# One slot fewer with an odd loop end, and routing weights scaled on ScalarE, in a gated attention and expert kernel

## The chip, the cores and the metric

The kernel runs on 1 core of one Trainium2 chip. The metric is the device time of one execution in microseconds, as the median of several runs. Before the change that median is 1625.39 us over 3 runs, which spread from 1623.1 to 1625.71 us.

## What is computed

The reference takes x and a context of shape (8, 512, 1024). It has two halves, each added to x behind a tanh gate:

```
x = x + tanh(g_xattn[0]) * mixing(ctx, ctx, layernorm(x), ssm_kernel, D)    # 64 heads of 8, causal long convolution
x = x + tanh(g_ffn[0])   * experts(layernorm(x), G, gate_w, up_w, down_w, lora_A, lora_B)
```

Only the second half touches the change. For each of 4096 tokens (rows of 1024 numbers) it forms softmax scores over 8 experts and keeps the two best. An expert is a gated product, silu(x gate_w) * (x up_w), of width 128, followed by a product with down_w back to 1024. Each token's result is the sum of its two experts' outputs, weighted with their scores, plus a low-rank part (lora_A, lora_B) weighted in the same way.

## The kernel before, in words

The work has four stages, one after the other, each in blocks that end with a barrier of all engines.

**Mixing** (`attend`, up to about 1019 us) computes the first half, writes x and the normalised rows to DRAM, and leaves the router logits and low-rank products of all tokens in the tile `lr`.

**Routing** (`route_tokens`, line 817) decides which token goes where. The 8192 pairs of a token and a chosen expert are sorted by expert into *slots* of 128 rows, and each expert's share is rounded up to whole slots. `SLOTS` (line 61) is 2 * 4096 / 128 + 8 = 72. VectorE runs a long chain of short instructions in which each waits for the one before (`link`, line 875). It ends its first part with the sums of the chosen experts (line 920, named "chosen") and the masked weights `wt` of the low-rank part (line 922, named "weights"). Then line 925 multiplies the two top scores of each token, `top`, with the gate `gt` into `keep.w`, in two instructions of 128 x 32; these values are used in the last stage alone. Then come: a memset of `cum` (line 927), a wait for the counts that TensorE forms in PSUM (`cnt_done`, set by line 1019), a rounding of the counts to slots (lines 929 to 931), eight additions for the running sum (line 933), and the place of each pair (lines 935 to 945). Line 948 (`is_slot`) and line 953 (`is_row`) compare places with slot and row numbers over large tiles. Lines 959 to 964 fill the table of which expert each slot belongs to. Lines 890 (helper `low`) subtract pieces of the transposed low-rank product. Line 968 casts the token number of every row of every slot, `token`, from PSUM.

Beside it, GpSimd multiplies `lr` by `wt` (line 987, 128 x 4096, released by "weights"), forms `slot_number` in four instructions (line 994), and after `token` issues the gathers of the first rows (line 812). ScalarE does an exponential, two casts and the tanh `gt` (lines 974 to 977), and then waits for the first transposes of TensorE (line 980). TensorE counts (lines 1008 to 1019), transposes `lr` (line 1025, after line 987) and multiplies `is_row` with `slot_number` (line 1037, 64 products that wait for lines 994 and 953).

**Experts on slots** (`experts_on_slots`, line 1043) runs over the slots in a software pipeline with two buffers. For slot k TensorE transposes the rows of slot k+1 (line 1192), multiplies slot k with the gate and up weights in 24 products (lines 1204 to 1206), multiplies slot k-1 with the down weights in 6 products (lines 1218 to 1220) and transposes the gated result (line 1227). ScalarE and VectorE cast and subtract (lines 1117, 1153, 1125, 1166, 1129, 1170) and copy the result of slot k-1 out of PSUM into `made` (lines 1135 and 1160, half each). GpSimd stores `made` to DRAM (line 1095) and gathers the rows of slot k+3 (line 812). The SP queue loads the next experts' weights (line 774) and, at line 800, tiles of x for the last stage. On TensorE, ScalarE and VectorE slots 0 and 1 are written out, slots 2 to 69 are a loop of 34 turns with two slots each, and slots 70 and 71 are written out again. At the end GpSimd waits for all stores (line 1109).

**Combining** (`combine`, line 1264) goes through 32 tiles of 128 tokens: TensorE forms the low-rank part (lines 1326 to 1328), GpSimd gathers each token's two expert rows (line 1299), VectorE adds all up with the weights `keep.w` (lines 1310, 1314), and SP stores the result (line 1289).

Of the kernel before, what the change touches and what calls it, by code (L numbers as in the profile page):

```python
# [22 lines left out]
F32R = mybir.dt.float32r  # L23
ALU = mybir.AluOpType
# [3 lines left out]
P = 128  # L28
# [5 lines left out]
NT = CH // CT  # L34
# [17 lines left out]
E, F, R = 8, 128, 16  # L52
# [4 lines left out]
TOKENS = NT * P  # L57
GT = 4
NB = 24
LANDED = 32 * NT // E  # L60
SLOTS = 2 * TOKENS // P + E


def view(ap, dims, shift=0):
# [4 lines left out]
class Constants:  # L69


    def __init__(self, nc, ctx, g_xattn, g_ffn, ident, order, utri, ones, iota, grid, number):
        sb = lambda n, s: ctx.enter_context(nc.sbuf_tensor("const_" + n, s, F32))
        self.g_xattn, self.g_ffn = sb("g_xattn", [P, 1]), sb("g_ffn", [P, 1])
        self.ident, self.utri, self.ones = sb("ident", [P, P]), sb("utri", [P, P]), sb("ones", [P, P])
        self.order = sb("order", [P, E])
        self.iota = sb("iota", [P, P])
        self.grid = sb("grid", [P, SLOTS])
        self.number = sb("number", [P, NT])
        self.first = [(self.ident, ident), (self.g_xattn, g_xattn)]  # L80
        self.later = [(self.g_ffn, g_ffn), (self.order, order), (self.utri, utri), (self.ones, ones), (self.iota, iota),
                      (self.grid, grid), (self.number, number)]
# [663 lines left out]
class Chosen:  # L746


    def __init__(self, nc, ctx):
        sb = lambda n, s, dt=F32: ctx.enter_context(nc.sbuf_tensor(n, s, dt))  # L750
        self.lt_hi = sb("lt_hi", [P, TOKENS], F32R)
        self.lt_lo = sb("lt_lo", [P, TOKENS], F32R)
        self.row = sb("row", [P, 2, NT], mybir.dt.uint32)
        self.w = sb("wsel", [P, 2, NT])
        self.token = sb("token", [P, SLOTS], mybir.dt.uint32)
        self.table = sb("table", [P, 2, SLOTS], mybir.dt.int32)
        self.ends = sb("ends", [P, E], mybir.dt.int32)


# [57 lines left out]
def route_tokens(nc, keep, weights, rows, lr, constants, normed_d, whi_d, wlo_d):  # L817

    ctx = ExitStack()
    with ctx:  # L820
        sb = lambda n, s, dt=F32: ctx.enter_context(nc.sbuf_tensor(n, s, dt))
# [5 lines left out]
        order, iota, grid, number = constants.order, constants.iota, constants.grid, constants.number  # L827
# [9 lines left out]
        place, slot_i, row_i = sb("place", [P, 2, NT]), sb("slot_i", [P, 2, NT], I32), sb("row_i", [P, 2, NT], I32)  # L837
        slot_f, row_f = sb("slot_f", [P, 2, NT]), sb("row_f", [P, 2, NT])
        is_row = sb("is_row", [P, 2, NT, P], F32R)
        is_slot = sb("is_slot", [P, 2, NT, SLOTS])  # L840
        groups = sb("groups", [P, NT // GT, E], F32R)
        slot_number = sb("slot_number", [P, 2, NT, SLOTS], F32R)
        ended = sb("ended", [P, SLOTS, E])
        expert = sb("expert", [P, SLOTS])
        CNT, IDX = ps("CNT", [P, HALF]), ps("IDX", [P, HALF])
        TOT = CNT[:, NT * E:(NT + 1) * E]
        LT = [ps(f"LT{p}", [P, L]) for p in range(3)]
# [14 lines left out]
        with nc.Block() as block:  # L862
# [8 lines left out]
            def _(eng):  # L871
# [3 lines left out]
                def link(ins, name=None):  # L875

                    n[0] += 1
                    at[name] = n[0]
                    ins.then_inc(rt, 1)
                    eng.wait_ge(rt, n[0])  # L880

                def step(ins, name):

                    n[0] += 1
                    at[name] = n[0]
                    ins.then_inc(rt, 1)
# [31 lines left out]
                with nc.allow_low_precision("counts up to 32 are exact"):  # L918
# [2 lines left out]
                eng.wait_ge(misc, 3)  # L921
                link(V.scalar_tensor_tensor(out=wt[:], in0=chosen[:].bitcast(F32), scalar=gt[:, 0:1], in1=sc[:],
                                            op0=ALU.mult, op1=ALU.mult), "weights")
                for c in range(2):
                    V.tensor_scalar(keep.w[:, c, :], top[c][:], gt[:, 0:1], None, ALU.mult)

                link(V.memset(cum[:], 0.0))
                eng.wait_ge(cnt_done, 1)
                link(V.tensor_scalar(nti[:], TOT, float(P - 1), float(P), ALU.add, ALU.max))
# [15 lines left out]
                link(V.tensor_copy(slot_f[:], slot_i[:]))  # L945

                for c in range(2):
                    step(V.tensor_tensor(is_slot[:, c], slot_f[:, c, :].rearrange("p (t o) -> p t o", o=1).to_broadcast([P, NT, SLOTS]),
                                         grid[:].rearrange("p (o s) -> p o s", o=1).to_broadcast([P, NT, SLOTS]), ALU.is_equal),
                         "slot%d" % c)  # L950
                    for half in range(2):
                        part = slice(half * NT // 2, (half + 1) * NT // 2)
                        step(V.tensor_tensor(is_row[:, c, part],
                                             row_f[:, c, part].rearrange("p (t o) -> p t o", o=1).to_broadcast([P, NT // 2, P]),
                                             iota[:].rearrange("p (o n) -> p o n", o=1).to_broadcast([P, NT // 2, P]),
                                             ALU.is_equal), "row%d%d" % (c, half))
                low(0)

                link(V.tensor_tensor(ended[:], grid[:].rearrange("p (s o) -> p s o", o=1).to_broadcast([P, SLOTS, E]),
                                     end.rearrange("p (o e) -> p o e", o=1).to_broadcast([P, SLOTS, E]), ALU.is_ge))  # L960
                link(V.tensor_reduce(expert[:], ended[:], AX.X, ALU.add))
                link(V.tensor_scalar(keep.table[:, 0, :], expert[:], float(E - 1), None, ALU.min))
                link(V.tensor_scalar(keep.table[:, 1, :], keep.table[:, 0, :], 1, None, ALU.bitwise_and))
# [1 line left out]
                low(1)  # L965
                low(2)
                eng.wait_ge(idx_done, 1)
                V.tensor_copy(keep.token[:], IDX[:, 0:SLOTS]).then_inc(token_done, 1)
                low(3)

            @block.scalar
            def _(eng):
                eng.wait_ge(rt, at["logits"])
                nc.scalar.activation(sc[:], sc[:], ACT.Exp).then_inc(ex_done, 1)
                nc.scalar.copy(utri_r[:], utri[:]).then_inc(misc, 1)
                nc.scalar.copy(ones_r[:], ones[:]).then_inc(misc, 1)
                nc.scalar.activation(gt[:], gate[:], ACT.Tanh).then_inc(misc, 1)
                for g in range(LG):
                    eng.wait_ge(lt_done, g + 1)
                    nc.scalar.copy(keep.lt_hi[:, L * g:L * (g + 1)], LT[g % 3][:]).then_inc(lthi_done, 1)  # L980

            @block.gpsimd
            def _(eng):

                eng.wait_ge(rt, at["weights"])
                lora = lr[:, :, 0:ER].rearrange("p t (e r) -> p t e r", e=E)
                nc.gpsimd.tensor_tensor(lora, lora, wt[:].rearrange("p t (e o) -> p t e o", o=1).to_broadcast([P, NT, E, R]),
                                        ALU.mult).then_inc(lw_done, 1)
                for c in range(2):

                    eng.wait_ge(rt, at["slot%d" % c])
                    for half in range(2):
                        part = slice(half * NT // 2, (half + 1) * NT // 2)
                        nc.gpsimd.tensor_tensor(slot_number[:, c, part], is_slot[:, c, part],
                                                number[:, part].rearrange("p (t o) -> p t o", o=1).to_broadcast([P, NT // 2, SLOTS]),
                                                ALU.mult).then_inc(num_done, 1)

                eng.wait_ge(token_done, 1)
                for k in range(2):
                    rows.gather(eng, keep, normed_d, k)  # L1000

            @block.tensor
            def _(eng):
# [28 lines left out]
                for c in range(2):  # L1032
                    for half in range(2):
                        eng.wait_ge(num_done, 2 * c + half + 1)
                        eng.wait_ge(rt, at["row%d%d" % (c, half)])
                        for t in range(half * NT // 2, (half + 1) * NT // 2):
                            mm = nc.tensor.matmul(IDX[:, 0:SLOTS], is_row[:, c, t, :], slot_number[:, c, t, :],
                                                  start=c == 0 and t == 0, stop=c == 1 and t == NT - 1)
                mm.then_inc(idx_done, 1)
                turn(3)  # L1040
# [2 lines left out]
def experts_on_slots(nc, keep, constants, weights, rows, base, x1_d, lb_d, whi_d, wlo_d, normed_d, made_d):  # L1043

    ctx = ExitStack()
    with ctx:
# [27 lines left out]
        with nc.Block() as block:  # L1074
# [15 lines left out]
            def _(eng):  # L1090
# [15 lines left out]
                        store(k - 1)  # L1106
                store(SLOTS - 1)
                for p in range(2):
                    eng.wait_ge(made_out[p], 16 * (SLOTS // 2))

            @block.scalar
            def _(eng):
# [26 lines left out]
                nc.scalar.copy(base.lb_hi[:], base.lb[:]).then_inc(base.lb_high, 1)  # L1139
                slot(0, 0, first=True)  # L1140
                slot(1, 1)
                with eng.Fori(1, SLOTS // 2 - 1) as j:
                    for p in range(2):
                        slot(2 * j + p, p)
                slot(SLOTS - 2, 0)
                slot(SLOTS - 1, 1, last=True)
                copy_out(SLOTS - 1, 1)

            @block.vector
            def _(eng):  # L1150
# [24 lines left out]
                eng.wait_ge(base.lb_high, 1)  # L1175
                nc.vector.tensor_tensor(base.lb_lo[:], base.lb[:], base.lb_hi[:].bitcast(F32), ALU.subtract)
                slot(1, 1)
                with eng.Fori(1, SLOTS // 2 - 1) as j:
                    for p in range(2):
                        slot(2 * j + p, p)  # L1180
                slot(SLOTS - 2, 0)
                slot(SLOTS - 1, 1, last=True)
                copy_out(SLOTS - 1, 1)

            @block.tensor
            def _(eng):
# [66 lines left out]
                transposes(0, 0)  # L1253
                slot(0, 0, first=True)
                slot(1, 1)
                with eng.Fori(1, SLOTS // 2 - 1) as j:
                    for p in range(2):
                        slot(2 * j + p, p)
                slot(SLOTS - 2, 0)
                slot(SLOTS - 1, 1, last=True)  # L1260
                second_product(SLOTS - 1, 1, eng.snap(parity[1], min_val=0, max_val=1))


def combine(nc, keep, base, x1_d, made_d, out_d):
# [129 lines left out]
```

## Time and profile before

| What | Value |
|---|---|
| Median of 3 runs | 1625.39 us (1623.1 to 1625.71) |
| Time of the profiled execution | 1624.56 us |
| Its span, first to last instruction | 1622.7 us |
| Mean granted clock of TensorE | 0.947 of full speed |
| TensorE matmul busy | 1457.9 us, 90% |
| TensorE weight load busy | 1393.6 us, 86% |
| VectorE busy | 1251.0 us, 77% |
| GpSimd busy | 1072.0 us, 66% |
| ScalarE busy | 760.1 us, 47% |

The profiled execution took 1624.56 us as a run and 1622.7 us between its first and last instruction, so 1.86 us lie around the span. The stages stand at about 0 to 1019 us (mixing), 1019 to 1076 us (routing), 1076 to 1475 us (experts) and 1475 us to the end (combining). Busy time is a sum over the whole span. What an edit is worth is to be read in its own stage.

### The profile page before, as it was taken

To read this page: it belongs to the slowest core of one execution; us is meant where nothing else is said; L and a number is where in the kernel's file an instruction comes from. 1 tells how busy PE (TensorE), PEld (TensorE's weight loads), DVE (VectorE), ACT (ScalarE), POOL (GpSimd) and SP (SyncE) were. 2 spreads that over 40 slices of the span, in tenths; PEclk is the share of its full clock that TensorE was granted. 3 is DMA by queue.
4 is the path that set the end of the run, shared out by engine and by line. 5 is a ranking of instruction groups with operands and counts; after the bars stand their busy time and mean duration, and the time that the engine had idled before them with its cause. 6 is when DMAs were issued, how large, how long until landed. Compare 5 with 4: busy or idle time off the path is not lost. (4 is left out here: it accounts for less than half of the span.)

```text
span 1622.7 us, 32674 instructions
## 1 busy us (share of the span) xinstructions
PE 1457.9 (90%) x10532; PEld 1393.6 (86%) x10533; DVE 1251.0 (77%) x1799; ACT 760.1 (47%) x1297; POOL 1072.0 (66%) x761
## 2 busy tenths in 40 slices
PE   3999999999999999999999997369999999995553
PEld 3999999999999999999999997369999989894331
DVE  3999999999999999999999996854444444444798
ACT  5555655655656656656656652123333333330000
POOL 6989889889889889889889881332322323224454
PEclk9999999999999999999999998569999999997577
DMA  6766766766766766766766761426888888867998
GB/s 199 212 200 212 224 198 211 225 202 206 228 191 215 230 200 204 226 198 209 233 198 202 231 197 75 156 79 219 300 301 311 302 292 299 278 232 259 404 379 343
DMA packets 119598, 376.40 MB, mean 232 GB/s; under 512 B 14032, under 2 KB 14544, under 8 KB 119568
## 3 DMA queue, kind: packets, MB, share of 16 engines
q1 hardware_dynamic: 89616, 266.96, 51.7%
q0 software_dynamic: 29952, 109.07, 19.1%
q8 instruction: 16, 0.26, 0.1%
q14 instruction: 14, 0.11, 0.0%
HBM read 261.74 MB, written 114.23 MB: 232 GB/s over the span
## 5 line engine op out<-in xcount | busy, mean ns | idle before, releaser
L527 DVE TENSOR_REDUCE oT<-z 128x128 f32<-128x1280 f32 x256 | 380.4, 1486 | 7.8
L628 PE MATMUL Y<-kvhi,t_hi 128*128 128x288 f32 x1280 | 381.7, 298 | 0.0
L629 PE MATMUL Y<-kvlo,t_hi 128*128 128x288 f32 x1280 | 378.0, 295 | 0.0
L630 PE MATMUL Y<-kvhi,t_lo 128*128 128x288 f32 x1280 | 377.3, 295 | 0.0
L302 POOL TENSOR_TENSOR kvlo<-kv,kvhi 128x1152 fp32r<-128x1152 f32 x128 | 340.7, 2684 | 0.0
L285 POOL TENSOR_TENSOR kv<-cT 128x768 f32<-128x768 f32 x128 | 238.2, 1861 | 9.0 <-DMA cT<-in_c 9.0
L629 PEld LDWEIGHTS Y<-kvlo,t_hi 128*128 128x128 f32 x1280 | 241.2, 188 | 0.0
L630 PEld LDWEIGHTS Y<-kvhi,t_lo 128*128 128x128 f32 x1280 | 241.1, 188 | 0.0
L628 PEld LDWEIGHTS Y<-kvhi,t_hi 128*128 128x128 f32 x1280 | 240.8, 188 | 0.0
L510 DVE TENSOR_TENSOR z<-Y,qT 128x512 f32<-128x512 f32 x256 | 177.1, 692 | 50.5 <-PE Y L630 41.8
L1095 POOL DMA_DIRECT2D made_rows<-made x72 | 41.0, 569 | 252.8 <-DVE made L1160 246.7
L1204 PE MATMUL GU<-wt_hi,xu_hi 128*128 x576 | 169.1, 294 | 0.0
L1205 PE MATMUL GU<-wt_hi,xu_lo 128*128 x576 | 163.1, 283 | 0.0
L1206 PE MATMUL GU<-wt_lo,xu_hi 128*128 x576 | 163.0, 283 | 0.0
L628 PE MATMUL Y<-kvhi,u_hi 128*128 128x288 f32 x512 | 155.3, 303 | 0.0
L296 POOL TENSOR_TENSOR diff<-kv 128x576 f32<-128x576 f32 x64 | 91.9, 1435 | 91.6 <-ACT kv L346 91.5
L630 PE MATMUL Y<-kvhi,u_lo 128*128 128x288 f32 x512 | 151.1, 295 | 0.0
L629 PE MATMUL Y<-kvlo,u_hi 128*128 128x288 f32 x512 | 150.8, 295 | 0.0
L1153 DVE TENSOR_TENSOR xu_lo<-XU,xu_hi 128x1024 fp32r<-128x1024 f32 x72 | 88.2, 1225 | 77.5 <-ACT xu_hi L1117 76.1
L357 ACT CAST kvhi<-kv 128x1152 fp32r<-128x1152 f32 x128 | 140.7, 1149 | 0.0
L513 DVE TENSOR_TENSOR z<-Y,qT 128x384 f32<-128x384 f32 x256 | 140.3, 548 | 0.0
L506 DVE TENSOR_TENSOR Y<-Y,common 128x576 f32<-128x576 f32 x128 | 97.6, 763 | 31.0 <-PE Y L630 31.0
(173 smaller groups left out, 3537.0 us busy)
## 6 DMA issues: line engine op xcount, KB each, us to landing
made_rows<-made POOLq DMA_DIRECT2D x72, 512.0 KB
cT<-in_c SPq DMA_DIRECT2D x32, 768.0 KB, 8.1
t_hi<-khi SPq DMA_DIRECT2D x64, 384.0 KB, 3.7
t_lo<-klo SPq DMA_DIRECT2D x64, 384.0 KB, 5.1
u_hi<-kshi SPq DMA_DIRECT2D x64, 320.0 KB, 5.9
u_lo<-kslo SPq DMA_DIRECT2D x64, 320.0 KB, 6.8
x_nat<-in_x SPq DMA_DIRECT2D x32, 512.0 KB, 4.1
x<-x_new SPq DMA_DIRECT2D x32, 512.0 KB, 4.9
```

Of the source, the lines that this page charges most:

```text
L285: nc.gpsimd.tensor_tensor(view(o, [[YC, NC // 2], [IB, ND - 1], [1, IB]], IB), view(cc, [[WR, NC // 2], [0, ND - 1], [1, IB]]), view(cc, [ ...
L302: nc.gpsimd.tensor_tensor(kvlo[h][:, c0:c0 + NC // 2, :], kv[:, c0:c0 + NC // 2, :], kvhi[h][:, c0:c0 + NC // 2, :].bitcast(F32), ALU.subt ...
L357: nc.scalar.copy(kvhi[h][:, c0:c0 + NC // 2, :], kv[:, c0:c0 + NC // 2, :]).then_inc(kvhi_done, 1)
L510: nc.vector.tensor_tensor(view(zz, [[ZC, 2], [2 * SK, ND], [2, IB]]), view(y, [[HALF, 2], [IB, ND], [1, IB]]), view(q, [[WR, 2], [0, ND], ...
L513: nc.vector.tensor_tensor(view(zz, [[ZC, 2], [2 * IB, ND - 1], [2, IB]], 1), view(y, [[HALF, 2], [IB, ND - 1], [1, IB]], IB), view(q, [[WR ...
L527: nc.vector.tensor_reduce(oT[p][:, 2 * r:2 * r + 2, h * IB:(h + 1) * IB], view(z[s][:], [[ZC, 2], [2, IB], [2 * IB, ZS], [1, 2]]), AX.XY, ...
L628: nc.tensor.matmul(out, w_hi[:, w], m_hi[:, c, :], start=start, stop=False)
L629: nc.tensor.matmul(out, w_hi[:, w], m_lo[:, c, :], start=False, stop=False)
L630: return nc.tensor.matmul(out, w_lo[:, w], m_hi[:, c, :], start=False, stop=stop)
L1204: nc.tensor.matmul(out, xt_hi[p][:, c, :], wh, start=c == 0, stop=False)
L1205: nc.tensor.matmul(out, xt_lo[p][:, c, :], wh, start=False, stop=False)
L1206: mm = nc.tensor.matmul(out, xt_hi[p][:, c, :], wl, start=False, stop=c == NC - 1)
```

## The change

It does four things.

- `SLOTS` is 71 instead of 72. A second constant `SG`, 72, keeps the width of all tables and of all routing instructions as it was.
- The three loops of the expert stage still cover slots 2 to 69; behind them stands slot 70 alone, in buffer 0, as the last one. Slot 71 is gone from all engines, with its gather and its store. The final waits for the stores count 36 stores for buffer 0 and 35 for buffer 1.
- The DRAM tensor of made rows has 71 slots instead of 72.
- The two multiplications of line 925 leave VectorE. ScalarE does them, with its `mul` of a tile by a per-partition scalar, after its tanh and a wait for "chosen".

```diff
-SLOTS = 2 * TOKENS // P + E
+SLOTS = 2 * TOKENS // P + E - 1
+SG = SLOTS + 1
...
-                for c in range(2):
-                    V.tensor_scalar(keep.w[:, c, :], top[c][:], gt[:, 0:1], None, ALU.mult)
-
                 link(V.memset(cum[:], 0.0))
...
                 nc.scalar.activation(gt[:], gate[:], ACT.Tanh).then_inc(misc, 1)
+                eng.wait_ge(rt, at["chosen"])
+                eng.wait_ge(misc, 3)
+                for c in range(2):
+                    nc.scalar.mul(keep.w[:, c, :], top[c][:], gt[:, 0:1])
                 for g in range(LG):
...
                 for p in range(2):
-                    eng.wait_ge(made_out[p], 16 * (SLOTS // 2))
+                    eng.wait_ge(made_out[p], 16 * ((SLOTS + 1 - p) // 2))
...
-                with eng.Fori(1, SLOTS // 2 - 1) as j:
+                with eng.Fori(1, SLOTS // 2) as j:
                     for p in range(2):
                         slot(2 * j + p, p)
-                slot(SLOTS - 2, 0)
-                slot(SLOTS - 1, 1, last=True)
-                copy_out(SLOTS - 1, 1)
+                slot(SLOTS - 1, 0, last=True)
+                copy_out(SLOTS - 1, 0)
```

The last hunk stands in the same form for ScalarE, VectorE and TensorE (there with `second_product` in place of `copy_out`). All other hunks put `SG` where `SLOTS` stood as a width.

## Rows read from the trace of the kernel before

**Rows 1.** Stretches of the span: length, busy time and count per engine, TensorE clock, DMA
```profile
1037.00:1069.00 32.00, 19.81 (x95) 19.15 (x95) 30.81 (x38) 2.94 (x3) 16.51 (x5) 0.55 0.01 3
...
1077.00:1088.00 11.00, 7.65 (x44) 7.11 (x45) 2.74 (x3) 4.66 (x6) 1.87 (x2) 0.67 0.48 144
...
1200.00:1330.00 130.00, 129.43 (x961) 120.80 (x960) 61.23 (x97) 50.09 (x97) 38.32 (x50) 1.00 0.89 303
...
1520.00:1570.00 50.00, 31.44 (x72) 19.56 (x72) 43.84 (x37) 0.00 (x0) 28.08 (x25) 0.61 1.00 383
```

**Rows 2.** The chain that ended last, by line, from the page
```profile
DMA pick<-made_rows,row 5%; DVE base L1314 1%; POOL pick L1299 1%; DVE wt_lo L1314 0%; DVE wt_hi L1314 0%; DVE lr L1314 0%; DVE slot_rows L1314 0%; POOLq L1280 0%; DVE lr L1310 0%; DVE base L1310 0%; DVE wt_hi L1310 0%; DVEq L1313 0%; ACTq L1280 0%
```

**Rows 3.** Timeline of VectorE in the routing: start us, length us, engine, line
```profile
1029.50 7.25 DVE L925 TENSOR_SCALAR wsel<-top,gt 128x32 f32<-128x32 f32 x1
...
1036.67 0.23 DVE L925 TENSOR_SCALAR wsel<-top,gt 128x32 f32<-128x32 f32 x1
...
1036.94 0.17 DVE L929 TENSOR_SCALAR nti<-CNT 128x8 int32<-128x8 f32 x1
1037.14 0.17 DVE L930 TENSOR_SCALAR nti<-nti 128x8 int32<-128x8 int32 x1
...
1037.56 1.52 DVE L933 TENSOR_TENSOR cum<-cum,nt 128x1 f32<-128x1 f32 x8
...
1042.60 2.56 DVE L948 TENSOR_TENSOR is_slot<-slot_f,const_grid 128x2304 f32<-128x2304 f32 x1
```

**Rows 4.** Timeline of GpSimd in the routing
```profile
1029.54 7.17 POOL L987 TENSOR_TENSOR lr<-lr,wt 128x4096 f32<-128x4096 f32 x1 [49.93 <-DVE wt L922]
...
1045.24 4.09 POOL L994 TENSOR_TENSOR slot_number<-is_slot,const_number 128x1152 fp32r<-128x1152 f32 x1 [8.53 <-DVE is_slot L948]
```

**Rows 5.** Timeline of VectorE, later in the routing
```profile
1045.08 2.28 DVE L953 TENSOR_TENSOR is_row<-row_f,const_iota 128x2048 fp32r<-128x2048 f32 x1
...
1047.28 4.20 DVE L953 TENSOR_TENSOR is_row<-row_f,const_iota 128x2048 fp32r<-128x2048 f32 x1
...
1062.12 1.21 DVE L890 TENSOR_TENSOR lt_lo<-LT,lt_hi 128x1024 fp32r<-128x1024 f32 x1
...
1068.41 0.22 DVE L968 CAST token<-IDX 128x72 uint32<-128x72 f32 x1
```

**Rows 6.** Groups of VectorE by form: busy us, mean ns of one
```profile
L943 DVE TENSOR_SCALAR slot_i<-slot_i 128x64 int32<-128x64 int32 x1 | 0.2, 186 | 0.0
```

**Rows 7.** Timeline of TensorE in the routing
```profile
1031.42 0.35 PE L1019 MATMUL CNT<-sums,ones_r 128*128 128x8 f32 x1
...
1064.22 3.63 PE L1037 MATMUL IDX<-slot_number,is_row 128*128 128x72 f32 x16 [0.50 <-POOL slot_number L994]
```

**Rows 8.** Groups of ScalarE by form
```profile
L346 ACT ACTIVATE kv<-cT 128x256 f32<-128x256 f32 x128 | 46.4, 412 | 0.0
```

**Rows 9.** Timeline of ScalarE in the routing
```profile
1038.77 1.01 ACT L980 CAST lt_hi<-LT 128x1024 fp32r<-128x1024 f32 x1 [17.14 <-PE LT L1025]
```

**Rows 10.** Timeline of ScalarE at the end of the experts: copies of slots 67, 68, 69 and 71
```profile
1450.25 0.59 ACT L1135 COPY made<-DD 128x512 f32<-128x512 f32 x1 [1.11 <-PE DD L1220]
...
1455.50 0.58 ACT L1135 COPY made<-DD 128x512 f32<-128x512 f32 x1 [1.19 <-PE DD L1220]
...
1460.68 0.58 ACT L1135 COPY made<-DD 128x512 f32<-128x512 f32 x1 [1.11 <-PE DD L1220]
...
1467.97 0.58 ACT L1135 COPY made<-DD 128x512 f32<-128x512 f32 x1 [2.16 <-PE DD L1220]
```

**Rows 11.** Timeline of the SP queue and of GpSimd around the stage's end
```profile
1422.82 10.97 SPq L800 DMA_DIRECT2D wt_lo<-x  x3
...
1475.90 0.99 POOL L1299 DMA_INDIRECT pick<-made_rows,row  x1 [6.17 <-ACTq L1280]
```

**Rows 12.** Timeline of TensorE in the experts: eight transposes, early and late
```profile
1081.59 1.94 PE L1192 MATMUL XU<-const_ident,slot_rows 128*128 128x128 f32 x8 [2.45 <-DVE xu_lo L1153]
...
1455.34 1.03 PE L1192 MATMUL XU<-const_ident,slot_rows 128*128 128x128 f32 x8
```

More of the change, by code:

```diff
@@ L77, in __init__ @@
         self.iota = sb("iota", [P, P])
-        self.grid = sb("grid", [P, SLOTS])
+        self.grid = sb("grid", [P, SG])
         self.number = sb("number", [P, NT])
@@ L754, in __init__ @@
         self.w = sb("wsel", [P, 2, NT])
-        self.token = sb("token", [P, SLOTS], mybir.dt.uint32)
-        self.table = sb("table", [P, 2, SLOTS], mybir.dt.int32)
+        self.token = sb("token", [P, SG], mybir.dt.uint32)
+        self.table = sb("table", [P, 2, SG], mybir.dt.int32)
         self.ends = sb("ends", [P, E], mybir.dt.int32)
@@ L839, in route_tokens @@
         is_row = sb("is_row", [P, 2, NT, P], F32R)
-        is_slot = sb("is_slot", [P, 2, NT, SLOTS])
+        is_slot = sb("is_slot", [P, 2, NT, SG])
         groups = sb("groups", [P, NT // GT, E], F32R)
-        slot_number = sb("slot_number", [P, 2, NT, SLOTS], F32R)
-        ended = sb("ended", [P, SLOTS, E])
-        expert = sb("expert", [P, SLOTS])
+        slot_number = sb("slot_number", [P, 2, NT, SG], F32R)
+        ended = sb("ended", [P, SG, E])
+        expert = sb("expert", [P, SG])
         CNT, IDX = ps("CNT", [P, HALF]), ps("IDX", [P, HALF])
@@ L947, in _ @@
                 for c in range(2):
-                    step(V.tensor_tensor(is_slot[:, c], slot_f[:, c, :].rearrange("p (t o) -> p t o", o=1).to_broadcast([P, NT, SLOTS]),
-                                         grid[:].rearrange("p (o s) -> p o s", o=1).to_broadcast([P, NT, SLOTS]), ALU.is_equal),
+                    step(V.tensor_tensor(is_slot[:, c], slot_f[:, c, :].rearrange("p (t o) -> p t o", o=1).to_broadcast([P, NT, SG]),
+                                         grid[:].rearrange("p (o s) -> p o s", o=1).to_broadcast([P, NT, SG]), ALU.is_equal),
                          "slot%d" % c)
@@ L957, in _ @@
                 low(0)
-                link(V.tensor_tensor(ended[:], grid[:].rearrange("p (s o) -> p s o", o=1).to_broadcast([P, SLOTS, E]),
-                                     end.rearrange("p (o e) -> p o e", o=1).to_broadcast([P, SLOTS, E]), ALU.is_ge))
+                link(V.tensor_tensor(ended[:], grid[:].rearrange("p (s o) -> p s o", o=1).to_broadcast([P, SG, E]),
+                                     end.rearrange("p (o e) -> p o e", o=1).to_broadcast([P, SG, E]), ALU.is_ge))
                 link(V.tensor_reduce(expert[:], ended[:], AX.X, ALU.add))
@@ L967, in _ @@
                 eng.wait_ge(idx_done, 1)
-                V.tensor_copy(keep.token[:], IDX[:, 0:SLOTS]).then_inc(token_done, 1)
+                V.tensor_copy(keep.token[:], IDX[:, 0:SG]).then_inc(token_done, 1)
                 low(3)
@@ L994, in _ @@
                         nc.gpsimd.tensor_tensor(slot_number[:, c, part], is_slot[:, c, part],
-                                                number[:, part].rearrange("p (t o) -> p t o", o=1).to_broadcast([P, NT // 2, SLOTS]),
+                                                number[:, part].rearrange("p (t o) -> p t o", o=1).to_broadcast([P, NT // 2, SG]),
                                                 ALU.mult).then_inc(num_done, 1)
@@ L1036, in _ @@
                         for t in range(half * NT // 2, (half + 1) * NT // 2):
-                            mm = nc.tensor.matmul(IDX[:, 0:SLOTS], is_row[:, c, t, :], slot_number[:, c, t, :],
+                            mm = nc.tensor.matmul(IDX[:, 0:SG], is_row[:, c, t, :], slot_number[:, c, t, :],
                                                   start=c == 0 and t == 0, stop=c == 1 and t == NT - 1)
@@ L1177, in _ @@
                 slot(1, 1)
-                with eng.Fori(1, SLOTS // 2 - 1) as j:
+                with eng.Fori(1, SLOTS // 2) as j:
                     for p in range(2):
                         slot(2 * j + p, p)
-                slot(SLOTS - 2, 0)
-                slot(SLOTS - 1, 1, last=True)
-                copy_out(SLOTS - 1, 1)
+                slot(SLOTS - 1, 0, last=True)
+                copy_out(SLOTS - 1, 0)
             @block.tensor
@@ L1255, in _ @@
                 slot(1, 1)
-                with eng.Fori(1, SLOTS // 2 - 1) as j:
+                with eng.Fori(1, SLOTS // 2) as j:
                     for p in range(2):
                         slot(2 * j + p, p)
-                slot(SLOTS - 2, 0)
-                slot(SLOTS - 1, 1, last=True)
-                second_product(SLOTS - 1, 1, eng.snap(parity[1], min_val=0, max_val=1))
+                slot(SLOTS - 1, 0, last=True)
+                second_product(SLOTS - 1, 0, eng.snap(parity[0], min_val=0, max_val=1))
 def combine(nc, keep, base, x1_d, made_d, out_d):
@@ L1383 @@
         "iota": np.ascontiguousarray(np.broadcast_to(np.arange(P, dtype=np.float32), (P, P))),
-        "grid": np.ascontiguousarray(np.broadcast_to(np.arange(SLOTS, dtype=np.float32), (P, SLOTS))),
+        "grid": np.ascontiguousarray(np.broadcast_to(np.arange(SG, dtype=np.float32), (P, SG))),
         "number": np.ascontiguousarray(np.arange(TOKENS, dtype=np.float32).reshape(NT, P).T),
```

## The prediction, made before the changed kernel was run

> **What bounds the kernel now.** I read the stretches of the span first, because the engines' shares of the whole mix stages with different limits. In the experts' stage TensorE is busy 129.43 of 130 us at full clock, so this stage is bound by TensorE. In the stretch of the routing VectorE is busy 30.81 of 32 us while TensorE and GpSimd have long gaps. In the combining the DMA engines have a share of 1.00 [rows 1], and the chain that ended last runs through the gathers of that stage [rows 2]. The stages follow each other with barriers, so a time saved before the combining moves its start and nothing else: each stage's saving counts in full if the end of that stage moves. Mixing is not touched.
>
> Then I read the routing line by line. The first of the two multiplications of line 925 takes 7.25 us, its twin of the same shape 0.23 us [rows 3]. GpSimd's line 987 starts 0.04 us after the first one and ends at 1029.54 + 7.17 = 1036.71 us [rows 4]; the VectorE instruction ends at 1036.75 us. It does not work for 7.25 us. It is held until the GpSimd instruction is through.
>
> **Part 1: a slot less.** The copies out of PSUM tick once per slot. In the steady state the step is 1455.50 - 1450.25 = 5.25 us; the last three steps are different, since the pipeline empties, and the last copy comes 12.47 us after that of slot 68 [rows 10]. The new loop has the same 34 turns, and behind it stands a last slot with the old form of the end (no transposes, no gather), so the emptying has the same three steps and what falls out is one step of the steady kind: -5.25 us. It is slot 71, whose work is the same as that of any other whether its rows are real or not. Its gather and its store go too; they are 1 of 72 each and the stage does not wait for DMA, so they count 0. Gone with TensorE's cover, they would still be a load less, never a load more. The buffer of the last slot is now 0; its copy waits for 35 earlier stores of that buffer, as slot 71's did for 35 of the other, so the odd end adds no wait. The end of the stage is the last store, its landing and the barrier: GpSimd sits idle 6.17 us before the first gather of the combining [rows 11]. That tail comes after the last copy in both kernels and is kept. SP's last tiles of x are issued by 1422.82 + 10.97 = 1433.79 us [rows 11], about 34 us ahead of the last copy; with 5.25 us less they are still far ahead, so SP is no new bound.
>
> **Part 2: the multiplications leave VectorE.** Naively 7.25 + 0.23 us fall off the busiest engine of the stage. But who is held next? After the change VectorE has behind line 922: the memset of line 927, the wait for the counts, line 929, line 930, line 931, line 933. The counts end at 1031.42 + 0.35 = 1031.77 us [rows 7]. Line 929 reads PSUM, and a VectorE instruction with one input in PSUM passes beside GpSimd: line 890 at 1062.12 us takes 1.21 us, about 1.2 ns for each of 1024 elements, while GpSimd was in its fourth line 994, which ended shortly before 1064.22 us [rows 5, 7]. So 929 ends near 1032.1 us. Line 930 is of the same kind as 925, a scalar operation from SBUF to SBUF. Its form seems to be one that takes two elements at a time: 64 elements take 186 ns [rows 6] and 8 take 0.17 us [rows 3], 14 to 16 ns for 56 more, where the two-input line 953 needs 2.28 us / 2048 = 1.11 ns for each [rows 5]. I take it that 930 is held as 925 was, until 1036.71 + 0.04 = 1036.75 us. Before, it ended at 1037.14 + 0.17 = 1037.31 us: the gain is 0.56 us.
>
> The bounds: should 930 and 931 pass, the first addition of line 933 is held. It has two inputs in SBUF, and such an instruction is held too: line 953 takes 2.28 us where GpSimd came second and 4.20 us where GpSimd's line 994 was under way, ending 2.15 us after it [rows 4, 5]. That addition ended at 1037.56 + 0.19 = 1037.75 us and would end at 1036.75: 1.0 us. Should already the memset be held, it goes from about 1036.91 to 1036.75 us: 0.16 us. Nothing held at all is a rival below. I take 0.56 us, by line 925, the nearest row in kind.
>
> The Trainium skill, page SBUF — State Buffer, section "Who interferes with whom", says that the port pair shared by VectorE and GpSimd is a lock held for a whole instruction, which binds a VectorE copy or scalar operation in a two-port mode, and one with two SBUF inputs beside a GpSimd instruction that reads SBUF, while one SBUF input outside these modes passes, and so does a memset on this chip. By that rule 927 and 929 pass and 930 or 933 is held, so that the saving is 0.56 to 1.0 us; a count of VectorE's busy time alone would have said 7.48 us.
>
> What is behind this point moves as a block. From line 948 at 1042.60 us on VectorE is back to back, GpSimd's four line 994 are interleaved with it by the same holding, the last 16 products start with the end of the fourth at 1064.22 us, and `token` follows at 1068.41 us [rows 3, 5, 7]. All of it starts from line 948. TensorE's transposes start with the end of GpSimd's line 987, which does not move; they need not, since TensorE is busy in 19.81 of the stretch's 32 us only [rows 1]. The gathers of line 812 on the GpSimd queue are released by `token` and move with it.
>
> **Part 3: the same on ScalarE.** Two more instructions of 32 columns, after a wait for "chosen" at about 1029 us. A ScalarE operation on 256 columns takes 0.41 us [rows 8], so two cost at most 0.8 us. Queued behind them is only line 980, which starts at 1038.77 us after 17.14 us of idle [rows 9]: 9 us of cover, so 0. Gone with cover they would cost 0.8 us. Nobody but the combining, 440 us later, waits for their result.
>
> **The sum.** -5.25 - 0.56 + 0 = -5.81 us. The profiled execution took 1624.56 us, which gives 1618.75; it stood 0.83 us under the median of 1625.39 us, which gives 1619.6 us as the median, or -0.36%. A measurement of this kernel can tell about 0.2%, 3.3 us, from no change.
>
> **Rivals.**
>
> *A, nothing is held.* The instructions of 8 elements slip past GpSimd. Then line 929 runs at about 1031.95 instead of 1036.94 us, and all of the routing from there moves by 5.0 us: -5.25 - 5.0 = -10.25 us, 1615.1 us. For it: the held row of its kind is longer, 32 elements. Against it: both kinds of instruction that come next are seen held, and eight additions with two SBUF inputs stand in the chain. Chance 0.07.
>
> *B, the slot is not on the path.* The end of the expert stage is set by something else, SP or the landing of stores, and only part 2 stays: -0.6 us, 1624.8 us. Against it: the even step of 5.25 us with TensorE full, and the idle SP. Chance 0.03. With it goes the case that the shorter program costs something elsewhere, between 1 and 3 us.
>
> *C, slower: the clock.* TensorE works at 1.2 GHz (granted 0.5) in the routing and rises to 2.4 GHz in the first slots; the stretch 1077 to 1088 us has a mean of 0.67 [rows 1]. Eight transposes take 1.94 us there and 1.03 us late in the stage [rows 12], so a slot at the lower level costs up to 5.25 us more. Part 2 moves this start by half a microsecond, and with it the moment of the rise. If the rise came three slots later, the stage would be 15.75 us longer: -5.81 + 15.75 = +9.9 us, 1635.3 us. It turns the sign from 1.1 slots on. Against it: what TensorE does before the rise is the same as before. Chance 0.02.
>
> **How the numbers follow.** The forecast has 0.88, rival A 0.07, B 0.03, C 0.02. The forecast's own range: 0.16 to 1.0 us for part 2, some 1.3 us either way for the moment of the rise in the clock (part of one slot), and 1.3 us for the median of a few runs whose spread was 2.6 us: 1617.3 to 1621.9 us. To take in rival A it goes down to 1615.0. Above I stop at 1622.1. Faster by over 0.2% means under 1622.1 us: forecast and A with a little lost to noise, 0.93; within: 0.05; slower: 0.02.
>
> **What would show it.** Right: VectorE's line 930 takes some 4.6 us, starting near 1032.1 and ending within 0.1 us of the end of GpSimd's line 987; line 948 starts near 1042.0 us; 71 copies of line 1135 with the steady step of 5.25 us and 12.5 us for the last three; ScalarE's two multiplications under 0.5 us each near 1029 us; the first gather of the combining is near 1475.90 - 5.81 = 1470.1 us, and from there to the end it is 146.8 us as before (1622.7 - 1475.90). Wrong: line 930 and the first 933 at 0.2 us each and line 948 near 1037.6 us (A); a GpSimd idle much longer than 6.17 us before the combining (B); a granted clock of 0.5 past 1090 us (C). The combining is bound by DMA, and a change of its length by itself would make the total wrong with every step right.

## The result, and the profile after

The changed kernel takes 1618.32 us (median of 9 runs, 1615.43 to 1621.67), the kernel before 1624.12 us (median of 9, 1621.41 to 1627.71). The ratio is 0.9967 with a 95% interval of 0.9958 to 0.9977, that is 3.7 to 6.8 us less; the medians differ by 5.80 us. The forecast was 1619.6 us and 5.81 us less. Its profiled execution has a span of 1618.2 us.

VectorE and GpSimd in the routing come first, in timelines of the changed kernel (start us, length us, engine, line; line numbers have moved by a few).

```profile
1029.19 0.48 DVE L923 SCALAR_TENSOR_TENSOR wt<-chosen,gt,sc 128x256 f32<-128x256 f32 x1
1029.74 0.07 DVE L925 MEMSET cum<- 128x9 f32 x1
1032.11 0.17 DVE L927 TENSOR_SCALAR nti<-CNT 128x8 int32<-128x8 f32 x1 [2.30 <-PE CNT L1021]
1032.31 4.64 DVE L928 TENSOR_SCALAR nti<-nti 128x8 int32<-128x8 int32 x1
1036.99 0.17 DVE L929 CAST nt<-nti 128x8 f32<-128x8 int32 x1
...
1042.23 2.56 DVE L946 TENSOR_TENSOR is_slot<-slot_f,const_grid 128x2304 f32<-128x2304 f32 x1
...
1068.04 0.22 DVE L966 CAST token<-IDX 128x72 uint32<-128x72 f32 x1
```
```profile
1029.75 7.17 POOL L989 TENSOR_TENSOR lr<-lr,wt 128x4096 f32<-128x4096 f32 x1 [50.11 <-DVE wt L923]
```

These lines show what took the place of the 7.25 us of line 925 [rows 3]. The multiplications are gone; the shift of eight numbers (now line 928) lasts 4.64 us where it took 0.17, and ends at 1036.95 us, 0.03 us after GpSimd's product (1029.75 + 7.17 = 1036.92). The instruction before it reads PSUM and passes in 0.17 us while the same product runs. From the end of line 923 to the start of the large comparison it is now 12.56 us; before it was 13.15 us (line 922 there ended at 1028.97 + 0.48 = 1029.45 us, [rows 3] has the comparison): 0.59 us less.

ScalarE in the changed kernel has the two multiplications, 0.53 us together, and then 9.27 us of idle time before its next instruction, the line 982 that was line 980:

```profile
1029.19 0.53 ACT L979 ACTIVATE wsel<-top,gt 128x32 f32<-128x32 f32 x2 [7.33 <-DVE sums L921]
1038.99 1.01 ACT L982 CAST lt_hi<-LT 128x1024 fp32r<-128x1024 f32 x1 [9.27 <-PE LT L1027]
```

The end of the experts' stage, as copies of slots 67 to 70 on ScalarE:

```profile
1450.38 0.59 ACT L1137 COPY made<-DD 128x512 f32<-128x512 f32 x1 [1.11 <-PE DD L1220]
1455.63 0.59 ACT L1137 COPY made<-DD 128x512 f32<-128x512 f32 x1 [1.19 <-PE DD L1220]
1459.96 0.58 ACT L1137 COPY made<-DD 128x512 f32<-128x512 f32 x1 [1.11 <-PE DD L1220]
1462.89 0.58 ACT L1137 COPY made<-DD 128x512 f32<-128x512 f32 x1 [2.17 <-PE DD L1220]
```

and GpSimd's first gather of the combining:

```profile
1470.59 0.99 POOL L1298 DMA_INDIRECT pick<-made_rows,row  x1 [5.94 <-ACTq L1279]
```

The last three steps take 12.51 us (12.47 before, [rows 10]), so the odd end is no worse than the even one. The idle time before the gather is 5.94 us in place of 6.17 [rows 11].

The difference of the two spans, piece by piece, from such rows of the two timelines (the first copy of slot 0 began at 1093.00 us before and at 1092.86 us after):

| Piece | before, us | after, us | change |
|---|---|---|---|
| Start of the span to the end of `wt` | 1029.45 | 1029.67 | +0.22 |
| `wt` to the large comparison | 13.15 | 12.56 | -0.59 |
| comparison to the first copy | 50.40 | 50.63 | +0.23 |
| first to last copy of the experts | 374.97 | 370.03 | -4.94 |
| last copy to the first gather | 7.93 | 7.70 | -0.23 |
| first gather to the end | 146.80 | 147.61 | +0.81 |
| Span | 1622.7 | 1618.2 | -4.5 |

The two profiled executions thus differ by 4.5 us, the medians by 5.8. The pieces that the change does not touch, the first and the last, give back 1.03 us here; both differ as much between other executions of this study (the last piece is between 145.1 and 149.0 us).

### The profile page after: what moved, and what is told of

It is laid out like the page before. It is cut to its first block and busy times, and to the rows that moved or that the text cites. A ratio compares the mean times of both kernels' runs of the same rounds, so it can differ in the third digit from the quotient of the medians.

```text
span 1618.2 us, 32553 instructions
## 1 busy us (share of the span) xinstructions
PE 1458.0 (90%) x10493; PEld 1391.8 (86%) x10494; DVE 1245.6 (77%) x1793; ACT 758.7 (47%) x1295; POOL 1069.8 (66%) x759
```

## The experiments

**Each half alone.** The first kernel has 71 slots and the multiplications on VectorE, the second 72 slots and the multiplications on ScalarE.

```diff
+                for c in range(2):
+                    V.tensor_scalar(keep.w[:, c, :], top[c][:], gt[:, 0:1], None, ALU.mult)
                 link(V.memset(cum[:], 0.0))
```

> 71 slots with the odd end, the two multiplications back on VectorE. My theory: one steady step of 5.25 us less than before and nothing else, so about 5.25 us under the kernel before; the first multiplication of the routing weights again takes some 7.2 us. Rival A (nothing is held, the 7.25 us were work): the same here. Rival B (the slot is not on the path): no change against before.

```diff
-                    V.tensor_scalar(keep.w[:, c, :], top[c][:], gt[:, 0:1], None, ALU.mult)
...
+                    nc.scalar.mul(keep.w[:, c, :], top[c][:], gt[:, 0:1])
```

> 72 slots, only the two multiplications moved to ScalarE. My theory: the shift of the counts (the second rounding instruction on VectorE) takes about 4.6 us and ends with the long GpSimd product, and the total is 0.4 to 0.6 us under the kernel before, too little to be told from no change. Rival A (nothing is held): 5 us under before.

With 71 slots alone: 1618.43 us against 1624.25, ratio 0.9968 (0.9955 to 0.9981), or 5.2 us with 3.1 to 7.3; the medians differ by 5.8 us. The two multiplications take 7.40 us together again and the comparison stands 13.15 us behind `wt`, as before. With the move alone: 1622.96 us against 1624.25, ratio 0.9994 (0.9983 to 1.0004). That can't be told from no change, and it excludes the 5 us of rival A, which would be a ratio of 0.997. Its trace has the same 12.56 us as the changed kernel's, and the same held shift, here of VectorE:

```profile
1031.42 4.64 DVE L927 TENSOR_SCALAR nti<-nti 128x8 int32<-128x8 int32 x1
```

So nearly the whole gain is the slot.

**What the shift waits for: GpSimd or DMA.** The long product goes to VectorE; nothing else changes, and the experts' weights are still being loaded at that time.

```diff
+                lora = lr[:, :, 0:ER].rearrange("p t (e r) -> p t e r", e=E)
+                V.tensor_tensor(lora, lora, wt[:].rearrange("p t (e o) -> p t e o", o=1).to_broadcast([P, NT, E, R]),
+                                ALU.mult).then_inc(lw_done, 1)
                 link(V.memset(cum[:], 0.0))
...
-                nc.gpsimd.tensor_tensor(lora, lora, wt[:].rearrange("p t (e o) -> p t e o", o=1).to_broadcast([P, NT, E, R]),
-                                        ALU.mult).then_inc(lw_done, 1)
```

> The changed kernel, with the long product of the low-rank tile by its weights (128 x 4096) on VectorE ahead of the memset in place of GpSimd. My theory, that GpSimd's instruction holds VectorE: the product takes some 4.4 us on VectorE (1.04 to 1.11 ns for each element), from about 1029.7 to 1034.2 us, the shift of the counts then takes 0.17 us, and the large comparison starts about 2.4 us earlier than in the changed kernel; total 8.2 us under the kernel before. Rival (the wait belongs to the DMA load of this time, the weights being loaded at over 400 GB/s until about 1038 us): the shift stays long and ends near 1037 us as before, and the total is as that of the changed kernel, 5.8 us under before, or longer by up to 4.4 us.

Its timeline of VectorE:

```profile
1027.87 4.42 DVE L926 TENSOR_TENSOR lr<-lr,wt 128x4096 f32<-128x4096 f32 x1
1032.24 0.07 DVE L928 MEMSET cum<- 128x9 f32 x1
1032.35 0.17 DVE L930 TENSOR_SCALAR nti<-CNT 128x8 int32<-128x8 f32 x1
1032.55 0.17 DVE L931 TENSOR_SCALAR nti<-nti 128x8 int32<-128x8 int32 x1
...
1038.00 2.56 DVE L949 TENSOR_TENSOR is_slot<-slot_f,const_grid 128x2304 f32<-128x2304 f32 x1
```

The shift is back at 0.17 us while the DMA load is running (420 GB/s from 1032.5 to 1032.8 us, 414 GB/s beside the held shift of the changed kernel, 1033 to 1036 us), so the load is not what it waited for. The product costs VectorE 4.42 us, of which the wait for the counts (2.30 us of idle in the changed kernel) hides a half, and the comparison stands 10.17 us behind `wt`: 2.39 us less than in the changed kernel. The time is 1615.41 us against 1624.25, ratio 0.9950 (0.9937 to 0.9963), 8.8 us less by the medians (6.0 to 10.2 by the ratio) where 8.2 was expected.

**Is it held for a whole instruction?** The product stays on GpSimd, in four instructions of 128 x 1024.

```diff
+                for g in range(4):
+                    q = slice(g * NT // 4, (g + 1) * NT // 4)
+                    lora = lr[:, q, 0:ER].rearrange("p t (e r) -> p t e r", e=E)
+                    nc.gpsimd.tensor_tensor(lora, lora, wt[:, q].rearrange("p t (e o) -> p t e o", o=1).to_broadcast([P, NT // 4, E, R]),
+                                            ALU.mult).then_inc(lw_done, 1)
```

> The changed kernel, with the long GpSimd product cut into four of 128 x 1024. My theory, holding for a whole instruction: the shift of the counts, issued near 1032.3 us, is held only to the end of the piece that is running, some 1.1 us, the cast after it is held for the next piece and the first addition for the last, about 1.8 us each; all together is as long as before, the large comparison starts within 0.5 us of the changed kernel's. Rival (VectorE waits for the product's result or for DMA, not for an instruction): the shift takes some 4.6 us as in the changed kernel and the cast and the addition 0.2 us each.

VectorE, in this kernel's timeline, and GpSimd in the second fence:

```profile
1031.31 1.29 DVE L928 TENSOR_SCALAR nti<-nti 128x8 int32<-128x8 int32 x1
1032.63 1.85 DVE L929 CAST nt<-nti 128x8 f32<-128x8 int32 x1
1034.52 3.20 DVE L931 TENSOR_TENSOR cum<-cum,nt 128x1 f32<-128x1 f32 x8
...
1041.24 2.56 DVE L946 TENSOR_TENSOR is_slot<-slot_f,const_grid 128x2304 f32<-128x2304 f32 x1
```
```profile
1028.75 3.82 POOL L991 TENSOR_TENSOR lr<-lr,wt 128x1024 f32<-128x1024 f32 x2 [49.65 <-DVE wt L923]
...
1028.75 7.60 POOL L991 TENSOR_TENSOR lr<-lr,wt 128x1024 f32<-128x1024 f32 x4 [49.65 <-DVE wt L923]
```

The second fence has GpSimd's first two pieces and then all four of them as one row each. The second piece ends at 1028.75 + 3.82 = 1032.57 us and the shift at 1032.60 us; the four end at 1036.35 us.

Three instructions are held for one piece each in place of one for all: the shift 1.29 us, the cast 1.85, and the additions 3.20 where eight take 1.52. These are a shift, a cast and an addition, so all three kinds are held. The comparison stands 12.57 us behind the end of `wt` (1028.67 us), against 12.56: cutting gains nothing. One execution took 1617.96 us.

**What passes.** A memset of nine numbers is issued in the midst of the product.

```diff
-                link(V.memset(cum[:], 0.0))
                 eng.wait_ge(cnt_done, 1)
                 link(V.tensor_scalar(nti[:], TOT, float(P - 1), float(P), ALU.add, ALU.max))
+                link(V.memset(cum[:], 0.0))
```

> The changed kernel with the memset of 9 elements moved behind the rounding instruction that reads PSUM, so that it is issued at about 1032.3 us in the midst of the long GpSimd product. My theory, that a memset needs no part of what GpSimd holds: it takes 0.07 us and the shift behind it is held, 4.5 us. Rival (any VectorE instruction that touches SBUF alone is held): the memset takes 4.6 us and the shift 0.17 us. The total is the same in both cases.

```profile
1031.51 0.17 DVE L926 TENSOR_SCALAR nti<-CNT 128x8 int32<-128x8 f32 x1 [2.44 <-PE CNT L1021]
1031.74 0.07 DVE L927 MEMSET cum<- 128x9 f32 x1
1031.84 4.51 DVE L928 TENSOR_SCALAR nti<-nti 128x8 int32<-128x8 int32 x1
```

As expected, the memset passes in 0.07 us, and the shift behind it is held as before, with GpSimd's product from 1029.15 to 1036.32 us. Total 1617.74 us in one execution.

**The price of a slot.** 69 slots, loop of 33 turns, the odd end.

```diff
-SLOTS = 2 * TOKENS // P + E - 1
-SG = SLOTS + 1
+SLOTS = 69
+SG = 72
```

> The changed kernel with 69 slots in place of 71 (loop of 33 turns, then slot 68; the router fills 68 slots on these inputs, so no row is lost). My theory: the cost of a slot is one steady step whatever stands in it, so 10.5 us under the changed kernel, 16.3 us under the kernel before. Rival B in a new form (the slots at the end cost less than a step, since they are empty or since the stage's end has another bound): clearly less than 10.5 us under the changed kernel.

1607.48 us against 1623.76: 16.3 us less, ratio 0.9898 (0.9883 to 0.9913), so 14.1 to 19.0 us. Set against the changed kernel's 5.8 us less, which was timed at another time, it is 10.5 us for two slots, as expected. In the trace the way from the first to the last copy is 358.60 us, 11.4 us under the changed kernel's 370.03. The tail is the same again (copies of slots 65 to 68, ScalarE):

```profile
1439.36 0.59 ACT L1137 COPY made<-DD 128x512 f32<-128x512 f32 x1 [1.11 <-PE DD L1220]
1444.61 0.59 ACT L1137 COPY made<-DD 128x512 f32<-128x512 f32 x1 [1.19 <-PE DD L1220]
1448.91 0.59 ACT L1137 COPY made<-DD 128x512 f32<-128x512 f32 x1 [1.11 <-PE DD L1220]
1451.83 0.59 ACT L1137 COPY made<-DD 128x512 f32<-128x512 f32 x1 [2.16 <-PE DD L1220]
```

The slots taken away here were empty, and they cost a full step each. (This number of slots is enough for these inputs, which fill 68, but not for any input.)

**More off GpSimd, and an earlier cast.** Three kernels try to make the routing shorter still. The first puts the cast of the token numbers ahead of two subtractions of the changed kernel.

```diff
-                low(1)
-                low(2)
                 eng.wait_ge(idx_done, 1)
                 V.tensor_copy(keep.token[:], IDX[:, 0:SG]).then_inc(token_done, 1)
+                low(1)
+                low(2)
```

> The changed kernel with the cast of the token numbers ahead of the second and third subtraction of the low-rank pieces on VectorE. My theory: the cast waits only for the products now, starts some 0.2 to 0.4 us earlier against the large comparison, and the two subtractions hide behind the landing of the gathers: 0.2 to 0.4 us less, not to be seen in the total. Rival (VectorE's queue in front of the cast is what counts): up to 2.4 us less.

```profile
1065.84 0.23 DVE L964 CAST token<-IDX 128x72 uint32<-128x72 f32 x1 [1.65 <-PE IDX L1039]
```

The cast now waits 1.65 us for TensorE, and stands 37.86 us behind `wt` in place of 38.37: 0.51 us less, a little more than the 0.2 to 0.4 us expected. One execution took 1616.86 us.

The second and third have the long product on VectorE and form the slot numbers there too.

```diff
+                        for t in range(half * NT // 2, (half + 1) * NT // 2):
+                            ins = V.tensor_scalar(slot_number[:, c, t, :], grid[:], slot_f[:, c, t:t + 1], number[:, t:t + 1],
+                                                  ALU.is_equal, ALU.mult)
+                        ins.then_inc(num_done, 1)
```

> The kernel with the long product on VectorE, and in addition the slot numbers formed on VectorE alone: 64 scalar operations of 72 elements (compare with the place, times the token number) in place of two large comparisons and four GpSimd products. My theory: no instruction of VectorE is held any more, each row comparison takes 2.3 us; 16 small operations take 1.8 to 3.2 us; the token numbers are ready 0.6 to 3 us earlier after the start of this part than the 25.8 us there. Rival (the long row comparisons are long by themselves): two of the four still take 4.2 us.

> The kernel before this one in the list (all on VectorE), with the cast of the token numbers ahead of the second and third subtraction. My theory: the products of TensorE at 1.2 GHz, 16 in 3.63 us, become the bound of this part; the token numbers come 2 to 5 us earlier than in the kernel with only the long product moved, and the total is 10 to 13 us under the kernel before. Rival (the small operations cost 0.2 us each or more): less than 1 us gained over the kernel with only the long product moved, or slower than it.

From the timeline of VectorE in the kernel without the early cast (numbers_vector):

```profile
1045.79 3.72 DVE L952 TENSOR_SCALAR slot_number<-const_grid,slot_f,const_number 128x72 fp32r<-128x72 f32 x16
1049.42 2.29 DVE L955 TENSOR_TENSOR is_row<-row_f,const_iota 128x2048 fp32r<-128x2048 f32 x1
```

Half of this came as expected: all four row comparisons take 2.3 us, none takes the 4.20 of [rows 5], so that figure was holding. But 16 small operations take 3.7 us, 0.23 us each. With 3.7 + 2.2 us for each of four rounds VectorE takes 23.35 us where the interleaved pair took 19.52 us in the kernel before, and the token numbers come 39.05 us behind `wt`, 3.1 us later than with the product alone (35.98). The expectation, 0.6 to 3 us earlier, was wrong. The one execution took 1622.97 us. With the early cast on top they are 37.40 us behind `wt`, still 1.4 us later than with the product alone, where 2 to 5 us earlier was expected. The time is 1617.84 us against 1623.76, ratio 0.9964 (0.9951 to 0.9976), 5.9 us less by the medians where 10 to 13 were expected. In the traces that is slower than the product alone, as the rival had it; by the times alone the two can't be told apart, since their intervals overlap. TensorE was not the bound: between its groups of 16 products it waited 2.2 us for VectorE.

**The two gains together.** The long product on VectorE and the early cast, then both this kernel and the one with the product alone once more, since the first pair of timings came out in the wrong order.

> The changed kernel with the two edits that gained: the long product on VectorE, and the cast of the token numbers ahead of the second and third subtraction. My theory: the gains add, 2.4 us and 0.5 us on the way to the first gather, so 2.9 us under the changed kernel and 8.7 us under the kernel before. Rival (the second edit only moves the wait to the end of the part, or the first copy of the experts is tied to something else): no more than the kernel with the product alone.

> The long product on VectorE once more, timed beside the next kernel, since two kernels that differ by 0.5 us in the profile came out 2 us apart the other way. My theory: 8.2 us under the kernel before. Rival (the first timing was lucky): no more than the 5.8 us of the changed kernel.

> The long product on VectorE and the early cast once more. My theory: 8.7 us under the kernel before, within noise of the kernel with the product alone. Rival (the early cast costs something later, in the experts or the combining): 1 to 2 us slower than the kernel with the product alone, again.

| Kernel | us | against before | less (expected) | ratio (interval) |
|---|---|---|---|---|
| product alone, first | 1615.41 | 1624.25 | 8.8 (8.2) | 0.9950 (0.9937 to 0.9963) |
| product and cast, first | 1617.40 | 1624.23 | 6.8 (8.7) | 0.9954 (0.9940 to 0.9967) |
| product alone, again | 1616.20 | 1624.79 | 8.6 (8.2) | 0.9946 (0.9932 to 0.9959) |
| product and cast, again | 1614.86 | 1624.79 | 9.9 (8.7) | 0.9942 (0.9929 to 0.9956) |

The first pair is 2 us apart one way, the second 1.3 us the other. The early cast is there in the traces (35.46 and 35.45 us from `wt` to the cast, against 35.98 and 35.99) and is too small for these times to show; the rival that it costs something later is not borne out. Both kernels are under the kernel before by 0.5 to 0.6% and their medians are under the changed kernel's in both timings, but no timing set them beside the changed kernel itself, and their intervals overlap its own (0.9958 to 0.9977) a little in three of four. What the traces show in every case is 2.4 us, and 2.9 us with the cast, on the way from `wt` to the token numbers that release the first gathers. Not all of it reaches the experts. With the product alone the first copy of slot 0 stands 61.54 and 61.92 us behind `wt`, against 63.19 in the changed kernel, so 1.65 and 1.27 us of the 2.4 are left there; with the cast too it is 59.87 and 61.37 us, 3.3 and 1.8 us less. TensorE's clock makes much of the difference: the way from the first product of the stage to the first copy is 10.94 and 11.24 us with the product alone, against 10.26 in the changed kernel, and in the first of them 17 products start before the clock rises, against 10.

## Why the prediction was right

**What bounds.** Right. 71 slots alone gave the time of one slot, and two more slots less gave two more: TensorE sets the pace of that stage.

**Part 1, -5.25 us.** Right in mechanism and size. The step is 5.25 us, the last three 12.51 us. In the two profiled executions the stage shrank by 4.94 us. Not every step is a steady one: 13 of the 68 steps before the last three are over 5.3 us long in the kernel before, and 14 of 67 in the changed one, the longest 6.75 and 6.50 us, and the long steps add 5.5 and 5.8 us to the stage. Part of this is TensorE waiting for gathered rows, 1.20 and 0.54 us before and 0.90 and 0.29 us after, so the sentence that the stage does not wait for DMA is right for its pace and not for every slot; what makes the other steps long was not looked into. The profiles of the kernels with 71 slots range from 368.88 to 371.24 us from the first to the last copy. One thing was called kept and is not quite: the tail from the last copy to the first gather is 0.23 us shorter (below).

**Part 2, -0.56 us.** Right, with -0.59 measured. The step that could have failed was which instruction is held next. It is the shift, line 930 before and 928 now, for 4.64 us, and not the first addition. The argument that its form takes two elements at a time does not come out of its own numbers: 14 to 16 ns for 56 more elements is 0.25 to 0.29 ns for each, about a quarter of the 1.11 ns of line 953 and not a half. What is shown is that it is held. The other bounds are settled as well: the memset, which would have left 0.16 us, passes; the cast and the additions, which would have given 1.0 us, are held too, as the kernel with four pieces shows. The rule of the Trainium skill, page SBUF — State Buffer, section "Who interferes with whom", says which instructions wait and for how long, and the traces agree in every case tried: the shift, the cast and the first addition, all within SBUF, were held to within 0.1 us of the end of a GpSimd instruction, a PSUM input (0.17 us) and a memset (0.07 us) were not. That it is a port, and that the shift and the cast ran in a two-port mode, no run here can show.

**What is behind it moves as a block.** Right up to the token numbers, at 38.37 us behind `wt` against 38.96. At the first copy of the experts only 0.36 of the 0.59 us is left. TensorE's clock took 0.45 us of it, as the prediction had allowed either way. The timeline of TensorE at the stage's first product and where the rise comes, first in the kernel before and then in the changed kernel:

```profile
1083.19 0.56 PE L1204 MATMUL GU<-wt_hi,xu_hi 128*128 x1
...
1084.19 0.35 PE L1205 MATMUL GU<-wt_hi,xu_lo 128*128 x1
1084.38 0.28 PE L1206 MATMUL GU<-wt_lo,xu_hi 128*128 x1
1084.50 0.28 PE L1204 MATMUL GU<-wt_hi,xu_hi 128*128 x1
```

```profile
1082.60 0.56 PE L1204 MATMUL GU<-wt_hi,xu_hi 128*128 x1
...
1084.46 0.41 PE L1206 MATMUL GU<-wt_lo,xu_hi 128*128 x1
1084.67 0.33 PE L1204 MATMUL GU<-wt_hi,xu_hi 128*128 x1
1084.84 0.28 PE L1205 MATMUL GU<-wt_hi,xu_lo 128*128 x1
```

These products start 0.21 us apart at 1.2 GHz and 0.12 us apart at 2.4 GHz. Before, the first began at 1083.19 us and the clock rose at about 1084.3 us; after, the first began at 1082.60 us and the rise came at about 1084.8 us, so some five more products ran at the lower level. From the first product to the first copy it is 9.81 us before and 10.26 us after. The first gathers gave 0.22 us back: from the comparison to the first product it is 40.59 us before and 40.37 us after.

**Part 3, 0.** Right: 0.53 us on ScalarE with 9.27 us of idle time behind it.

**The rivals.** A (nothing is held) is excluded by the held shift, and by the ratio of the move alone. B (the slot is not on the path) is excluded by 71 and 69 slots. C (the clock rises three slots late) did not happen: the rise came about half a microsecond later in the span, and 2.2 us behind the stage's first product in place of 1.2 us. Its small form is real: it took back 0.45 us here and about 0.7 and 1.0 us more in the two profiles with the product alone. What sets the moment of the rise was not tried by itself.

**The sum** came out within 0.01 us of the difference of the medians. That is luck: the interval of the ratio is 3.1 us wide. In the two profiles the first gather of the combining came 5.31 us earlier (1470.59 us, where the prediction had 1470.1), and the whole span was 4.5 us shorter.

## What to carry to other kernels

When an instruction of one engine looks absurdly long, compare it with its twin, and see what ends at the same moment on the engine beside it: busy time may be waiting. Taking the waiting instruction away hands the wait to the next one of its kind; what gained here was to take away what it waits for, a product that VectorE does in 4.42 us where GpSimd needed 7.17 us and held VectorE for it. In a pipeline paced by one engine a turn of the loop costs a full step even if it computes nothing, so a bound that is one too high is worth counting out exactly. Here 8192 pairs are 64 slots of 128; eight shares, each rounded up by less than one slot, add less than 8 slots, and as the sum is a whole number it is at most 71. An expert without a token still gets one slot, and the sum stays within 71.

## What was not expected

The way from the last copy of the experts to the first gather of the combining depends on the number of slots, though all that is left then is one store, its landing and a barrier. It is 7.93 us in both profiles with 72 slots, 7.69 to 7.71 us in all eleven with 71, and 7.38 us with 69. That is 0.23 us for the first slot less and 0.16 us for each of the next two. With 72, 71 and 69 slots alike GpSimd issues the last store 1.23 us behind the last copy, and its transfer has ended some 2.5 us after that. So the difference lies behind the transfer, in its completion or in the barrier. What it is was not tried; it stays open.

A scalar operation of 72 elements on VectorE whose two scalars come from memory follows its like after 0.23 us and takes 0.31 us by itself, where operations of 64 elements with a constant or without a scalar follow each other after 0.11 us (the places' casts, 1041.24 and 1041.35 us in the changed kernel) and take 0.19 us. Which of their differences makes it, the scalars from memory, the second operation or the output type, was not tried.
